# Attention over edges: 32-row products in separate row groups, sums in a front bank, the mask on ScalarE, another order on each engine

**Trace summary.** One profiled execution on the slowest core, in us unless ns is written; L12 is line 12 of the kernel. 1 busy time (PEld: TensorE's weight loads), 2 busy tenths in 40 slices (PEclk: granted clock), 3 DMA queues, 4 the chain that ended last, 5 costly groups with the idle time before them and its releaser, 6 DMA issues. The chain is left out here.

```text
span 24175.8 us, 288463 instructions
## 1 busy us (share of the span) xinstructions
PE 17229.1 (71%) x72022; PEld 11288.0 (47%) x72022; DVE 16400.8 (68%) x29997; ACT 6865.4 (28%) x21890; POOL 13985.5 (58%) x12565
## 2 busy tenths in 40 slices
PE   3000077777767888888888888886888867777766
PEld 1000044444444555555555555554555555555655
DVE  4400766776646888888888888887555546664777
ACT  0000011111113444444444444443444422222111
POOL 0777545454524666666666666665777757775000
PEclk9999999999967888888888888887999989999666
DMA  3111033333332322233233233233555554445000
GB/s 152 43 50 54 19 101 98 98 98 98 98 75 70 79 76 77 78 79 79 79 79 80 77 80 79 79 80 73 142 144 143 143 117 115 116 115 109 8 8 9
DMA packets 1624394, 2054.07 MB, mean 85 GB/s; under 512 B 678618, under 2 KB 1120974, under 8 KB 1613606
## 3 DMA queue, kind: packets, MB, share of 16 engines
q0 software_dynamic: 554512, 970.48, 17.4%
q1 hardware_dynamic: 1049558, 1006.81, 13.2%
q10 hardware_dynamic: 20160, 74.70, 0.8%
HBM read 1387.31 MB, written 663.51 MB: 85 GB/s over the span
## 5 line engine op out<-in xcount | busy, mean ns | idle before, releaser
L1657 POOL DMA_INDIRECT att_from_src<-table_src,att_records x1824 | 2274.0, 1247 | 2023.7 <-DVE att_msg L1725 1165.1
L1442 POOL DMA_INDIRECT rad_gathered<-table,rad_records x1824 | 1912.1, 1048 | 2182.9 <-DMA rad_records<-records 1735.1
L1657 POOL DMA_INDIRECT att_from_dst<-table_dst,att_records x1824 | 2413.8, 1323 | 555.8 <-issue 555.8
L660 PE MATMUL lin_total<-lin_terms,lin_same_node 128*128 128x320 f32 x7296 | 2123.8, 449 | 435.5 <-issue 282.9
L776 PE MATMUL mes_total<-mes_terms,mes_same_node 128*128 128x272 f32 x7296 | 1904.1, 419 | 622.8 <-DVE mes_terms L740 621.6
L603 POOL DMA_INDIRECT lin_gathered<-table,lin_records x1824 | 1939.4, 1063 | 620.9 <-issue 515.8
L713 POOL DMA_INDIRECT mes_terms<-h,mes_records x1824 | 1912.7, 1049 | 621.8 <-issue 524.7
L374 POOL DMA_INDIRECT records<-bucket_records,bucket_place_i x1616 | 1717.6, 1063 | 685.8 <-issue 492.4
L776 PEld LDWEIGHTS mes_total<-mes_terms,mes_same_node 128*128 128x128 f32 x7296 | 1440.7, 202 | 1086.1 <-DVE mes_terms L740 603.9
L660 PEld LDWEIGHTS lin_total<-lin_terms,lin_same_node 128*128 128x128 f32 x7296 | 1402.3, 196 | 1156.9 <-issue 537.9
L1666 POOL DMA_INDIRECT records<-att_records x1596 | 1588.6, 995 | 486.6 <-issue 483.5
(11 more groups left out here) (313 smaller groups left out, 39777.9 us busy)
## 6 DMA issues: line engine op xcount, KB each, us to landing
sums<-lin_sums SPq DMA_DIRECT2D x456, 320.0 KB
sums<-mes_sums SPq DMA_DIRECT2D x456, 272.0 KB
att_row<-features_ordered SPq DMA_DIRECT2D x456, 256.0 KB
sums<-rad_sums SPq DMA_DIRECT2D x456, 192.0 KB
features_ordered<-rad_turned SPq DMA_DIRECT2D x456, 166.0 KB
att_rbf<-features_ordered SPq DMA_DIRECT2D x456, 160.0 KB
records<-bucket_dummy ACTq DMA_DIRECT2D x57, 1024.0 KB
rad_records<-records SPq DMA_DIRECT2D x456, 128.0 KB
```

Source lines behind the costliest of these rows:

```text
L660: last = nc.tensor.matmul(total[b % 2][:, k, 0:HALF], eq[:, b % 2, g, :], terms[:, b % 2, g, 2 * k:2 * k + 2, :].rearrange("p k w -> p (k ...
L1442: pool.indirect_dma_start(out=rows_g[:, b, g, :], out_offset=None, in_=e.tab0[:, :], in_offset=bass.IndirectOffsetOnAxis(ap=rec[:, b, g, S ...
L1657: pool.indirect_dma_start(out=to[:, c, g, :], out_offset=None, in_=table[:, :], in_offset=bass.IndirectOffsetOnAxis(ap=rec[:, b, g, col:co ...
```

**Starting point.**

| | before |
|---|---|
| time, median of 3 (lowest to highest) | 24196.64 us (24160.88 to 24235.06) |
| time of the profiled execution | 24177.51 us |
| its span | 24175.8 us |
| TensorE busy in the span | 17229.1 us (71%) |
| VectorE busy in the span | 16400.8 us (68%) |
| ScalarE busy in the span | 6865.4 us (28%) |
| GpSimd busy in the span | 13985.5 us (58%) |
| first to last score product of the attention | 7482.3 to 16690.8 us |

**Task.**

```python
w1 = rbf @ W_rbf                                  # radial weights, 16 -> 224
m1_s, m1_v = _cg_tp(msg_s, msg_v, y0, y1, w1...)  # products of node messages, edge vector, weights
a = (m1_s @ W_alpha).reshape(e, H, AS_)
a = jnp.where(a > 0, a, 0.2 * a)
a = jnp.sum(a * alpha_dot, axis=-1, keepdims=True)
amax = jax.ops.segment_max(a, dst, num_segments=n)
ex = jnp.exp(a - amax[dst])
den = jax.ops.segment_sum(ex, dst, num_segments=n)
alpha = ex / (den[dst] + 1e-16)
val_s = m1_s @ Ws_val
val_v = jnp.einsum('ecx,cd->edx', m1_v, Wv_val)
val_v = val_v * jax.nn.sigmoid(val_s @ Wg)[..., None]
val_s = jax.nn.sigmoid(val_s)
m2_s, m2_v = _cg_tp(val_s, val_v, y0, y1, w2...)
hs = (m2_s @ Ws_vlin).reshape(e, H, AS_)
hv = jnp.einsum('ecx,cd->edx', m2_v, Wv_vlin).reshape(e, H, AV, 3)
h = jnp.concatenate([hs, hv.reshape(e, H, AV * 3)], axis=-1)
agg = jax.ops.segment_sum(alpha * h, dst, num_segments=n)
```

**Patch.** Six things change in the attention. The mask `other` is made on ScalarE (a square of a scaled difference, subtracted in the maximum) and no longer on VectorE. The radial product of 80 rows by 384 columns becomes four products of 16 or 32 rows by 64 to 128 columns, in four rounds in which four tiles use four different row groups, with a semaphore between the rounds; the weights lie at rows 0, 32, 64 and 96 for it, and the features arrive by four loads. The vector part of the value products (96 rows by 384 columns) becomes, for three of the four tiles, three products of 32 rows by 128 columns in three rounds. The signs move into the edge records (one more VectorE operation per piece in the bucket phase), and ScalarE copies the products out with seven operations per tile where there were five. The sums are accumulated in a front bank (one of the four radial banks) in place of a back bank, and the radial product waits for the merge. Each engine gets another order, and the gathers run three macros ahead with a second message buffer.

```diff
 # vector engine
+            def head_maximum(m, c, h):
+                ...
+                nc.vector.tensor_tensor_reduce(junk[:, h % 2, :], B[h][:, :], other[:, c, :], 1.0,
+                                               old[:, h:h + 1], ALU.subtract, ALU.max,
+                                               top[:, c, h:h + 1]).then_inc(max_done, 1)
+            def ends(b, i):
+                ...
+                nc.vector.tensor_tensor(eq[:, b], spread(e.lane[:, :], 1, G), spread(rec[:, b, :, LOCAL], 2, P),
+                                        ALU.is_equal).then_inc(cmp_done, 1)
+                dve.wait_ge(gathered[c], 32 * G * (q + 1))
+                after(dve, m1_done, m - 1)
+                nc.vector.tensor_tensor(msg[:, c], ga[:, c], gb[:, c], ALU.add).then_inc(msg_done, 1)
             def message(b, i):
-                nc.vector.tensor_scalar(other[:, c, :], row[:, c, :], e.lane_col[:, 0:1], NO_SCORE,
-                                        ALU.not_equal, ALU.mult)
 ...
             def combine(b, i):
-                dve.wait_ge(z_copied, 4 * m + 4)
-                zt = z[:].rearrange("p g t (c u) -> p g (t c) u", u=V)
-                nc.vector.tensor_tensor(zt, zt, spread(rec[:, b, :, BY:BY + 20], 3, V), ALU.mult)\
+                for k in range(2):
+                    dve.wait_ge(z_copied, 4 * m + 2 * k + 2)
+                    zt = z[:, 2 * k:2 * k + 2].rearrange("p g t (c u) -> p g (t c) u", u=V)
+                    nc.vector.tensor_tensor(zt, zt, spread(rec[:, b, 2 * k:2 * k + 2, BY:BY + 20], 3, V), ALU.mult)\
+                        .then_inc(back_chain, 1)
 ...
-            pipeline(dve, macros, (-1, merge), (0, maxima), (1, message), (0, combine), (1, activated), depth=U)
+            pipeline(dve, macros, (0, first_maxima), (-1, merge), (0, last_maxima), (1, message), (2, ends), (0, combine),
+                     (1, leaky), (0, weigh), (1, gated), depth=U)
 # scalar engine
+                nc.scalar.activation(other[:, c, :], row[:, c, :], ACT.Square, bias=e.lane_far[:, 0:1], scale=FAR)\
+                    .then_inc(other_done, 1)
 ...
+                        nc.scalar.copy(to[:, :, 3 * V:], o[:, :, V:V + S])
+                        nc.scalar.copy(vec[:, 0], spread(o[:, 0, 0:V], 1, 3))
+                        nc.scalar.copy(vec[:, 1], o[:, 1:4, 0:V])
+                        nc.scalar.copy(vec[:, 2, 0:2], o[:, 2:4, V + S:])
+                        nc.scalar.copy(vec[:, 2, 2], o[:, 1, V + S:])
+                        nc.scalar.copy(vec[:, 3, 0], o[:, 3, V + S:])
+                        nc.scalar.copy(vec[:, 3, 1:3], o[:, 1:3, V + S:]).then_inc(z_copied, 1)
 # tensor engine
             def spread_scores(b, i):
-                after(pe, merged, m)
 ...
             def radial(b, i):
+                after(pe, merged, m - 1)
-                for g in range(G):
-                    last = nc.tensor.matmul(bank(g)[:, 0:E1], rbf[:, c, g * P:(g + 1) * P], e.wrbf[:, :],
-                                            start=True, stop=True)
+                for r in range(4):
+                    for t in range(G):
+                        k = (t + r) % 4
+                        n, (a, z) = (V, 16)[k < 2], ((S, 2 * S + V), (0, S), (), (2 * S + 3 * V, 2 * S + 6 * V))[k] or (0, 0)
+                        rows = slice(V * k, V * k + n)
+                        ...
+                        last = nc.tensor.matmul(o, rbf[rows, c, t * P:(t + 1) * P], w, start=True, stop=True)
+                    if r < 3:
+                        last.then_inc(w1_round, 1)
+                        pe.wait_ge(w1_round, 3 * m + r + 1)
 ...
+            def first_products(b, i):
+                ...
+                for t in range(3):
+                    nc.tensor.matmul(B[t][:, 0:S + V], vst[:, c, t * P:(t + 1) * P], e.mvs[:, :], start=True, stop=True)
+                for r in range(3):
+                    for t in range(3):
+                        k = (t + r) % 3
+                        rows = slice(V * k, V * k + V)
+                        mm = nc.tensor.matmul(B[t][:, P * (k + 1):P * (k + 2)], vvt[rows, c, t * P:(t + 1) * P],
+                                              e.mvv[rows, P * k:P * (k + 1)], start=True, stop=True)
+                        ...
+                    if r < 2:
+                        mm.then_inc(pk_round, 1)
+                        pe.wait_ge(pk_round, 2 * m + r + 1)
 ...
-                    last = nc.tensor.matmul(B[3][:, 0:NH], eq[:, c, t, :], pp[:, t, :],
+                    last = nc.tensor.matmul(bank(3)[:, 0:NH], eq[:, b, t, :], pp[:, t, :],
 ...
-            pipeline(pe, macros, (0, spread_scores), (1, radial), (0, products((0, 1))), (0, scores),
-                     (0, products((2, 3))), (1, values), (0, sums), depth=U)
+            pipeline(pe, macros, (1, radial), (0, first_products), (0, scores), (0, last_products), (1, values),
+                     (1, spread_scores), (0, sums), depth=U)
```

More of the change, by code:

```diff
@@ L23 @@
 NO_SCORE = -3.0e38
+FAR = 2.0 ** 50
 C3, C6 = 3.0 ** -0.5, 6.0 ** -0.5
@@ L164, in place_rbf @@
         loads.append((e.wrbf[16 * k:16 * k + 16, col:col + n], w["L1_gnn_W_rbf"][:, a:a + n]))
-    place_rbf(0, 0, 0, S)
-    place_rbf(4, S, S, S)
+    place_rbf(2, 0, S, S)
+    place_rbf(0, S, 0, S)
     place_rbf(0, 2 * S, 2 * S, V)
[L169 to L174, removed]
+    radials, dots, crosses = 2 * S + V, 2 * S + V, 2 * S + 4 * V
+    for block, (k, first) in enumerate(((4, 2 * S + V), (5, 2 * S + V), (7, 2 * S + V),
+                                        (6, 2 * S + 2 * V), (7, 2 * S + 2 * V), (4, 2 * S + 2 * V), (5, 2 * S + 2 * V))):
+        place_rbf(k, radials + V * block, first, V)
+    scales.append((e.wrbf[:, dots:crosses], C3))
+    scales.append((e.wrbf[:, crosses:2 * S + 8 * V], 2.0 ** -0.5))
     for h in range(H):
@@ L408, in set_local @@
                 dve.wait_ge(rec_loaded[b], 16 * (k // BUFS + 1))
+                minus = rec[:, b, 0:z - a, BY + 15:BY + 18]
+                nc.vector.tensor_scalar(minus, minus, -1.0, None, ALU.mult)
                 nc.vector.tensor_copy(rec[:, b, 0:z - a, LOCAL], number[:, a:z]).then_inc(local_ready, 1)
@@ L1568, in attention_phase @@
         rec, rec2 = sb("records", [P, U, G, REC]), sb("records2", [P, U, max(share), REC2 + 1])
-        rbf, row = sb("rbf", [80, 2, G * P]), sb("row", [P, 2, G * P])
+        rbf, row = sb("rbf", [P, 2, G * P]), sb("row", [P, 2, G * P])
         ga, gb = sb("from_src", [P, 2, G, DX]), sb("from_dst", [P, 2, G, DX])
-        msg, xs = sb("msg", [P, G, DX]), sb("weighted_s", [P, G, S])
+        msg, xs = sb("msg", [P, 2, G, DX]), sb("weighted_s", [P, G, S])
         t1, t2, t3 = (sb(f"product{k}", [P, G, 3, V]) for k in range(3))
@@ L1621, in load_turned @@
                 m, c = U * i + b, b % 2
-                after(sp, cmp_done, m - 1)
+                after(sp, other_done, m - 1)
                 sp.dma_start(row[:, c, :], e.ft[bass.ds(m * FT + (FT - 1), 1), :].broadcast_to([P, G * P]))\
@@ L1625, in load_turned @@
                 after(sp, w1_done, m - 1)
-                sp.dma_start(rbf[:, c, :], e.ft[bass.ds(m * FT, 80), :]).then_inc(rbf_loaded[c], 16)
+                for to, of, n in ((0, 0, 16), (V, S, 16), (2 * V, 16, V), (3 * V, V, V)):
+                    sp.dma_start(rbf[to:to + n, c, :], e.ft[bass.ds(m * FT + of, n), :]).then_inc(rbf_loaded[c], 16)
             def store(b, i):
@@ L1669, in send2 @@
                         in_=rec2[:, b, g, 0:REC2], in_offset=None).then_inc(rec2_sent[b], 16)
-            pipeline(pool, macros, (2, ends), (0, send2), depth=U)
+            pipeline(pool, macros, (3, ends), (0, send2), depth=U)
             if rest:
@@ L1687, in merge, with first_maxima @@
                 dve.wait_ge(sums_done, m + 1)
-                dve.wait_ge(back_chain, 4 * m + 4)
+                dve.wait_ge(back_chain, 5 * m + 5)
                 after(dve, stored[c], 16 * q)
-                nc.vector.tensor_tensor(acc[:, c, :], told[:, :], B[3][:, 0:NH], ALU.add).then_inc(merged, 1)
-            def maxima(b, i):
+                nc.vector.tensor_tensor(acc[:, c, :], told[:, :], bank(3)[:, 0:NH], ALU.add).then_inc(merged, 1)
+            def head_maximum(m, c, h):
+                dve.wait_ge(spread_done, H * m + h + 1)
+                after(dve, max_done, H * m + h - 1)
+                dve.sem_inc(dve_passed, 1)
+                nc.vector.tensor_tensor_reduce(junk[:, h % 2, :], B[h][:, :], other[:, c, :], 1.0,
+                                               old[:, h:h + 1], ALU.subtract, ALU.max,
+                                               top[:, c, h:h + 1]).then_inc(max_done, 1)
+            def first_maxima(b, i):
                 m, c, q = U * i + b, b % 2, (U // 2) * i + b // 2
@@ L1698, in maxima, with last_maxima @@
                                         ALU.mult, ALU.add).then_inc(old_done, 1)
+                dve.wait_ge(other_done, m + 1)
                 dve.wait_ge(old_done, m + 1)
[L1700 to L1706, removed]
```

(113 more changed lines are left out.)

46 lines of the change are left out of this document (22 added, 24 removed).

**Forecast.** The prediction took VectorE and TensorE waiting for each other in a loop as the attention's bound. Removing 2.27 us, less 0.1 and 0.5, gave 1.75 us per macro, times 456 about 800 us: 23400 us, range 22980 to 23880.

**Effect.** Change in run time: +4.1%.

| | before | after |
|---|---|---|
| time, median of four | 24178.76 us | 25181.56 us |
| ratio to before, 95% interval | 1 | 1.0411 (1.0397 to 1.0425) |
| span of the profiled execution | 24175.8 us | 25176.7 us |
| attention, first to last score product | 7482.3 to 16690.8 us | 7493.0 to 17675.7 us |
| packets on the instruction queue q14 | 72 | 628 |

What follows compares the result with a forecast made beforehand.

Steps and rivals of the forecast that it cites:

- 1.75 us less per macro: Attention, 456 macros: the net gain expected for each macro of about 20.1 us, about 800 us in all.
- The two waits and the mask: VectorE, per macro: 1.3 us waiting for spread scores, 0.47 us for sums, 0.50 us on the mask; all should go.
- TensorE's own work, about 17.7 us, hardly shrinks and nearly closes the loop: Attention, per macro: TensorE's busy time of about 17.7 us stays nearly the same and almost limits the macro.
- 2.3 us to the radial product: TensorE, attention: estimated length of the divided radial product, against about 1.8 us of VectorE maxima after the merge.
- some 0.1 us for splitting the large multiply: Attention, per macro: cost of splitting the large multiply, taken off the 2.27 us gain.
- 0.5 us of new waiting: VectorE, per macro: new wait for the radial product, which itself now waits for the merge.
- off the path: ScalarE, attention: grows by two to three us from 8.8 us without setting the macro's time.
- The strongest way to end slower: Round semaphores lengthen radial and value products; TensorE sets the macro at 20.7 us, about 24450 us; slower overall: chance 0.10.

**Why the prediction was wrong.**

The forecast was 23400 us, 1.75 us less per macro of 512 edges; the kernel took 25181.56 us against 24178.76, a ratio of 1.0411 (1.0397 to 1.0425). The two waits and the mask that it wanted off VectorE did go. Two costs that it did not have outweighed that, and what came back in place of the old waits was larger than it reckoned. Of the 1782 us between forecast and measurement, about 859 are the first cost, 645 the second and 278 the smaller gain; the kernel before was itself timed between 24179 and 24234 us, so these parts are good to some 55 us.

The main cause is an accident of placement, a term that the forecast put at nothing. In the changed kernel VectorE's loop body, four macros long, lies in its program so that VectorE stands still 4.84 us on average at 111 jumps back to its start, while instruction fetches of 8 KB run (628 packets against 72 before). TensorE falls idle behind it and, in the turn measured, starts again at a granted clock of 0.50, which makes about 7.3 us for the turn. With 40 small memsets ahead of the loop, which move the body and do nothing else, the ratio fell from 1.0411 to 1.0034 and the time by 859 us, to 24322.91 us; with 128 of them the wait was back and the time 25227.12 us. No term of the forecast spoke of it, and the trace of the kernel before gave no sign of it: from 10600 to 13600 us its instruction queue moved nothing. In the changed kernel the wait came once for each jump back, with five packets of 8 KB a turn (169 packets in the same 3000 us).

The second cause is the step "TensorE's own work, about 17.7 us, hardly shrinks and nearly closes the loop". It held the clock at its old 0.87. The work grew: TensorE was busy 19.4 us of a macro, and 18.9 with the loop body moved (0.922 x 20.49). The forecast looked for the price of the divided products in their own length, and there it was right: it gave 2.3 us to the radial product, and this took 2.25 us, against 2.85 before. The price is paid after them. The granted clock of the attention fell to 0.72 (0.75 without the wait at the turns), TensorE was at a granted 0.50 from the last of the divided value products through the scores and the transposes (13016.8 to 13026.4 us of the macro shown), and half a score took 0.57 us, where in the kernel before it took 0.36 at a granted 1.00. ScalarE's copies came later by that, and VectorE waited 2.2 us per macro for them (708.4/416 = 1.7 with the loop body moved), where before it waited 60.9/149 = 0.4 us. With the radial and the value products each made whole, and the loop body moved, the clock was 0.97 and the ratio 0.9777 (0.9750 to 0.9803). With the radial product alone whole the ratio was 0.9810, with the value products alone whole 1.0033, against 1.0034 with both divided: the divided radial product is the part that costs, 544 of 645 us. A busier TensorE did not get a higher clock here: with a useless product of 1.02 us added in each macro's idle time TensorE was 96% busy at a clock of 0.76, and with both products whole 83% busy at 0.97. With the useless product the kernel took 24321.55 us, as without it, so the idle time is not the reason. Why a divided product lowers the clock these runs do not tell, since the fewer rows and the semaphores between the rounds were never tried apart. Nor did any of them try a whole radial product of the old 80 rows: it had 128, the added ones zero. In the kernel before, with 80 rows, half a score did take 0.36 us.

Point by point, the rest:

- That VectorE's two waits vanish, 1.3 us for the spread scores and 0.47 us for the sums, and with them 0.50 us for the mask: right. After, the merge waited for nothing and the maxima only for VectorE's own operation before them, 58.6/134 = 0.44 us, a small term that the forecast left out.
- The "some 0.1 us for splitting the large multiply": no run shows that figure. The halves took 1.499 us each, the whole one 2.827 us before, so it was 2 x 1.499 - 2.827 = 0.17 us.
- "0.5 us of new waiting" for the radial product: too small. It was 1.2 us per macro in the changed kernel, 381.9/415 = 0.9 with the loop body moved, and 1.5 us with the product whole, at a granted clock of 0.97. TensorE's wait for the merge lies in it.
- The gain with both costs out of the way, so with whole products and the loop body moved: a macro of 18.95 us against 20.1, so 1.2 us, not the forecast 1.75. There VectorE's waits came out nearly where they were: 1.3 + 0.47 + 0.4 = 2.2 us before, 1.5 + 0.46 = 2.0 us then. Most of the gain is in its busy time, 16.9 us a macro against 17.8 (0.894 x 18.95, 0.883 x 20.1). The mask's 0.50 us is in that; the rest of it these runs do not tell.
- ScalarE's growth "off the path": by itself, yes. It was busy 10.0 us a macro, 1.2 more than before, but VectorE's wait for its copies was gone once TensorE's products were whole, with the seven copies still there.
- "The strongest way to end slower", a macro of 20.7 us set by TensorE because round semaphores lengthen the products: the size was near (20.4 us between turns), which is luck, since the reason was another. The radial product in rounds was shorter; the clock made the macro long.

In sum: order, mask and the rest about -2.2% (with the 128-row radial product and the clock of 0.97 that came with it), divided products +2.6%, the turn of the loop +3.8%.

**What to carry to other kernels.**

After any change to a long loop, look for "issue" waits that come once per turn at the first operation of the body, and for packets on the instruction queue inside the loop; if they are there, move the body (here by 40 instructions) before judging the change. Judge a divided TensorE product by the granted clock and by the length of the operations that follow it, not by its own length alone. When several things change at once, undo them singly: here a kernel 2.2% faster than the one before lay hidden under a loss of 4.1%.

**What the runs showed of the hardware that was not expected.**

- The place of a loop body of the same length decides whether it is fetched anew at each turn: 73 packets for the whole kernel at one place, 628 and 629 at two places 128 instructions apart. In the turn shown, the three fetches around the wait come in the microseconds that begin at 13030, 13033 and 13035.
- A divided radial product lowered the granted clock from 0.91 to 0.75 with divided value products after it, and from 0.97 to 0.81 with whole ones. TensorE's busy share did not go with the clock: 83% at 0.97, 96% at 0.76.
- Four float32 transposes took 0.60 us with both products whole (granted clock 1.00 from 13018.1 to 13018.7 us) and 1.06 us in the changed kernel (granted 0.50 from 13022.8 to 13023.9 us).
